# Expert results added into token accumulators in DRAM by scattering DMAs, instead of stored and gathered

### Which function is being tuned?

```python
x = x + L0_xattn(layernorm(x), ctx, ctx)
h = layernorm(x)
combine = (one_hot(tki, 32) * tkw[..., None]).sum(1)        # 8 of 32 experts, weights tkw
g = silu(einsum('th,eih->tei', h, w_gate)); u = einsum('th,eih->tei', h, w_up)
routed = einsum('tei,ehi->th', g * u * combine[:, :, None], w_down)
x = x + routed + (silu(h @ sh_gate.T) * (h @ sh_up.T)) @ sh_down.T
x = x + L1_xattn(layernorm(x), ctx, ctx, mask)
xn = layernorm(x) * gamma + beta
w, idx = top_k(softmax(xn @ router_w.T / TEMP), 2)          # 2 of 8 experts
wdense = sum(one_hot(idx, 8) * w[..., None], -2)
y = einsum('betf,efd->betd', silu(einsum('btd,edf->betf', xn, W1)), W2)
out = x + einsum('bte,betd->btd', wdense, y)
```

### Which lines change?

List rows grow from 256 numbers to 292 (layer 0) and 268 (layer 1): behind a token's row stand its number and its weights for all experts. Results are scaled, and GpSimd adds them by indirect DMAs to the rows of their tokens in DRAM: four accumulators in layer 0, one in layer 1. The first accumulator of layer 0 and the one of layer 1 start from x, the other three from zeros written at the end of the first attention. Layer 1's attention loads four tiles of accumulators for each token tile, and VectorE adds them up. The output is one copy from DRAM to DRAM. `ys`, all gathers, the diagonal matrices and their products, and the tables of result rows are gone.

```diff
 # SyncE
+            def x_load(t, odd):
+                wait(sp, "xsum", t - 1)
+                for k in range(ACCS):
+                    sp.dma_start(xin[odd][:, k, :], acc0[k][bass.ds(t * P, P), :]).then_inc(sem(f"xin{odd}"), 16)
...
+                    if l == 0 and isinstance(i, int) and NT - 3 <= i < NT:
+                        sp.dma_start(acc0[i - NT + 4].rearrange("(r p) d -> p r d", p=P), zeros[:].unsqueeze(1).to_broadcast([P, NT + 1, D])).then_inc(sem("fill"), 16)
...
                         first = load_values(mybir.EngineType.SP, tabs[0], p * 2, 2, E0 * CAP)
                         wait(sp, "ehT_mm0", p - 1)
+                        wait(sp, "ids_c0", p - 1)
+                        wait(sp, "wt_c0", p - 1)
                         for k, r in enumerate(first):
                             sp.dma_start(gat[:, 2 * j + k, :], lists[0][bass.ds(r, P), :]).then_inc(sem(f"hin0_{j}"), 16)
...
                     with sp.Fori(0, n) as q:
                         for j in range(2):
-                            p = q * 2 + j
-                            load(p + 4, j)
-                            row = sp.snap(p * (2 * P))
-                            sp.wait_ge(sem("y_c0"), p + 1)
-                            sp.dma_start(ys[0][bass.ds(row, 2 * P), :].rearrange("(t r) d -> r t d", r=P),
-                                         yo0[j].rearrange("p (t d) -> p t d", d=D)).then_inc(sem(f"y_st0_{j}"), 16)
+                            load(q * 2 + j + 4, j)
...
                         wait(sp, "ehT_mm1", t)
-                        sp.dma_start(gat[:, 0, :], lists[1][bass.ds(r, P), :]).then_inc(sem("hin1"), 16)
+                        wait(sp, "meta1", t)
+                        sp.dma_start(gat1, lists[1][bass.ds(r, P), :]).then_inc(sem("hin1"), 16)
...
                         up_weights(t + 2, 0)
                         load(t + 3)
                         up_weights(t + 2, 1)
-                        row = sp.snap(t * P)
-                        sp.wait_ge(sem("y_c1"), t + 1)
-                        sp.dma_start(ys[1][bass.ds(row, P), :], yo1).then_inc(sem("y_st1"), 16)
...
-            with sp.Fori(0, NT) as t:
-                sp.wait_ge(sem("fin"), t + 1)
-                sp.dma_start(out[bass.ds(t * P, P), :], xr(t)).then_inc(sem("out_st"), 16)
+            sp.dma_start(out.rearrange("(p r) d -> p (r d)", p=P), acc1[0:NT * P, :].rearrange("(p r) d -> p (r d)", p=P)).then_inc(sem("out_st"), 16)
 # GpSimd
+            def ids(p, j, q):
+                pool.wait_ge(sem(f"hin0_{j}"), q * 32 + 32)
+                pool.tensor_tensor(held0[:, 2 * j:2 * j + 2].unsqueeze(2), gat[:, 2 * j:2 * j + 2, D:D + 1].bitcast(U32), zeros[:, 0:2].bitcast(U32).unsqueeze(2), ALU.add).then_inc(sem("ids_c0"), 1)
+                pool.drain()
...
+                with pool.Fori(0, n) as q:
                     for j in range(2):
+                        p = q * 2 + j
+                        pool.wait_ge(sem("y_c0"), p + 1)
+                        pool.tensor_tensor(ids0[:, 2 * j:2 * j + 2], held0[:, 2 * j:2 * j + 2], zeros[:, 0:2].bitcast(U32), ALU.add)
+                        pool.drain()
+                        for k in range(2):
+                            pool.indirect_dma_start(out=acc0[2 * j + k], out_offset=bass.IndirectOffsetOnAxis(ap=ids0[:, 2 * j + k:2 * j + k + 1], axis=0),
+                                                    in_=yo0[j][:, k * D:(k + 1) * D], in_offset=None, compute_op=ALU.add).then_inc(sem(f"y_st0_{j}"), 16)
+                        ids(p + 2, j, q + 1)
+            def meta(t, dst):
+                e = load_values(mybir.EngineType.Pool, tabs[1], t + NTAB[1], 1, E1 - 1)[0]
+                pool.wait_ge(sem("hin1"), t * 16 + 16)
+                pool.tensor_tensor(dst[:, 0:1].bitcast(U32), gat1[:, D:D + 1].bitcast(U32), zeros[:, 0:1].bitcast(U32), ALU.add)
+                return pool.tensor_copy(dst[:, 1:2], gat1[:, bass.ds(e + (D + 1), 1)])
...
+                with pool.Fori(0, n) as t:
+                    pool.wait_ge(sem("y_c1"), t + 1)
+                    pool.tensor_tensor(ids1[:], now1[:, 0:1].bitcast(U32), zeros[:, 0:1].bitcast(U32), ALU.add)
+                    pool.drain()
+                    pool.indirect_dma_start(out=acc1, out_offset=bass.IndirectOffsetOnAxis(ap=ids1[:, 0:1], axis=0),
+                                            in_=yo1, in_offset=None, compute_op=ALU.add).then_inc(sem("y_st1"), 16)
+                    pool.tensor_copy(now1[:].bitcast(U32), nxt1[:].bitcast(U32)).then_inc(sem("now1"), 1)
+                    pool.drain()
+                    meta(t + 2, nxt1).then_inc(sem("meta1"), 1)
 # ScalarE, layer 0 experts
+                def weights(p, j, q, e):
+                    act.wait_ge(sem(f"hin0_{j}"), q * 32 + 32)
+                    wait(act, "y_c0", p - 1)
+                    for k in range(2):
+                        x = copy(wt0[:, 2 * j + k:2 * j + k + 1], gat[:, 2 * j + k, bass.ds(e[k] + (D + 1), 1)])
+                    x.then_inc(sem("wt_c0"), 1)
...
-                        act.wait_ge(sem(f"y_st0_{j}"), q * 16)
-                        copy(yo0[j], ps[6 + j][:]).then_inc(sem("y_c0"), 1)
+                        act.wait_ge(sem(f"y_st0_{j}"), q * 32)
+                        act.wait_ge(sem("wt_c0"), p + 1)
+                        for k in range(2):
+                            x = act.activation(yo0[j][:, k * D:(k + 1) * D], ps[6 + j][:, k * D:(k + 1) * D], ACT.Copy, scale=wt0[:, 2 * j + k:2 * j + k + 1])
+                        x.then_inc(sem("y_c0"), 1)
+                        weights(p + 2, j, q + 1, experts_of(p + 2))
 # VectorE
                     if on[2] and l == 1:
-                        combine(i + 2)
+                        dve.wait_ge(sem(f"xin{odd}"), (half + 2) * (16 * ACCS))
+                        done(dve.tensor_reduce(xr(i + 2), xin[odd][:].rearrange("p a d -> p d a"), AX.X, ALU.add), "xsum")
...
                     dve.wait_ge(sem("ey_mm1_1"), t + 1)
                     dve.wait_ge(sem("y_st1"), t * 16)
-                    dve.tensor_copy(yo1, ps[6][:, 0:D]).then_inc(sem("y_c1"), 1)
+                    dve.wait_ge(sem("meta1"), t + 1)
+                    dve.wait_ge(sem("now1"), t)
+                    dve.tensor_scalar(yo1, ps[6][:, 0:D], now1[:, 1:2], None, ALU.mult).then_inc(sem("y_c1"), 1)
 # TensorE, layer 1 attention
-                        if g == 3 and on[2] and l == 1:
-                            t = i + 2
-                            pe.wait_ge(sem(f"gath0_{odd}"), half * (16 * TOP0) + 2 * 16 * TOP0)
-                            pe.wait_ge(sem("diag"), t + 1)
-                            after(qk_use, qk_last, (on[1], "comb", i + 2))
-                            for k in range(TOP0):
-                                mm = pe.matmul(QK[:, 0:D], diag[:, k, :], gat0[odd][:, k, :], start=k == 0, stop=k == TOP0 - 1)
-                            mm.then_inc(sem("comb_mm"), 1)
```

More of the change, by code:

```diff
@@ L102, in wait @@
                 eng.wait_ge(sem(name), value)
[L105 to L106 removed]
+        ROWS = (ROW0, ROW1)
+        lists = [nc.dram_tensor(f"lists{l}", [e * CAP + P, ROWS[l]], F32, kind="Internal").ap() for l, e in enumerate((E0, E1))]
+        acc0 = [nc.dram_tensor(f"acc0_{a}", [NT * P + P, D], F32, kind="Internal").ap() for a in range(ACCS)]
+        acc1 = nc.dram_tensor("acc1", [NT * P + P, D], F32, kind="Internal").ap()
         x_res = sb("x_res", [P, NT * D])
         arena = sb("arena", [P, max(E0 * XW0, E1 * (KC * I1 + FC * D))])
[L112 removed]
+        at = iter(np.cumsum([E0 * XW0, 4 * KC * D, KC * 4 * P, KC * D, KC * E0, 2 * KC * P, 2 * TAB0, KC * P, KC * 2 * P, Q * ROW0, 4 * D]))
         def behind(n):
@@ L144, in build @@
         kT = sb("kT", [P, KC, 2, P])
-        rows0 = sb("rows0", [P, D])
+        hrows = [sb(f"hrows{j}", [P, ROW0]) for j in range(2)]
+        pad = sb("pad", [P, ROW0])
+        xin = [arena[:, j * ACCS * D:(j + 1) * ACCS * D].rearrange("p (a d) -> p a d", a=ACCS) for j in range(2)]
         vv = sb("vv", [P, H, VW])
@@ L197, in build @@
         two = lambda first, second: (first[:], second)
-        hs = [two(rows0, behind(D)), two(rows0, sact[:])]
         qTs = [two(qT, behind(KC * P).rearrange("p (c t) -> p c t", c=KC)), two(qT, tanh[:].rearrange("p (c t) -> p c t", c=KC))]
[L200 to L205, removed]
+        kTs = [two(kT, behind(KC * 2 * P).rearrange("p (c n t) -> p c n t", c=KC, n=2)), (kT[:], kT1)]
+        gat = behind(Q * ROW0).rearrange("p (q r) -> p q r", q=Q)
+        gat1 = arena[:, 4 * ACCS * D:4 * ACCS * D + ROW1]
         w1h = [arena[:, NT * TOP1 * D + k * KC * 512:][:, 0:KC * 512].rearrange("p (c n) -> p c n", c=KC) for k in range(2)]
         act1T = probsT[:].rearrange("p a h t -> p (a h t)")
-        ypos = sb("ypos", [P, NT * 8], U32)
-        gat1 = arena[:, 0:NT * TOP1 * D].rearrange("p (t d) -> p t d", d=D)
-        ein0 = [gat[:, 4 + 2 * j:6 + 2 * j, :].rearrange("p t d -> p (t d)") for j in range(2)]
+        ein = behind(4 * D)
```

(101 more changed lines are left out.)

110 lines of the change are left out of this document (48 added, 62 removed).

### What did one profiled run look like?

One profiled execution on the slowest core, in us unless ns is written; L12 is line 12 of the kernel. 1 busy time (PEld: TensorE's weight loads), 2 busy tenths in 40 slices (PEclk: granted clock), 3 DMA queues, 4 the chain that ended last, 5 costly groups with the idle time before them and its releaser, 6 DMA issues.

```text
span 1379.0 us, 25439 instructions
## 1 busy us (share of the span) xinstructions
PE 1200.6 (87%) x6796; PEld 1002.6 (73%) x6797; DVE 533.1 (39%) x1848; ACT 587.4 (43%) x1584; POOL 429.0 (31%) x538
## 2 busy tenths in 40 slices
PE   4999999999459999998489999999964999999940
PEld 3777887776248888886368787887753999999940
DVE  1346767756522222222045566666662000000013
ACT  1645556553024444444187667677521222222210
POOL 1005545555610000000656567675331000000036
PEclk9988989997669999999599889999755999999975
DMA  5442333322254444544333323332104556555544
GB/s 212 128 152 97 114 110 114 115 95 85 88 190 154 155 153 153 155 155 141 112 90 108 88 89 115 98 95 89 55 15 127 179 179 189 176 181 179 186 142 140
DMA packets 119664, 179.25 MB, mean 130 GB/s; under 512 B 16192, under 2 KB 84800, under 8 KB 119232
## 3 DMA queue, kind: packets, MB, share of 16 engines
q1 hardware_dynamic: 101376, 134.11, 31.0%
q0 software_dynamic: 15360, 41.96, 9.6%
q10 hardware_dynamic: 2880, 2.62, 0.6%
HBM read 121.36 MB, written 57.28 MB: 130 GB/s over the span
## 4 chain that ended last, share of the span: by engine, by line
PE 77%; POOL 6%; ACT 5%; issue 4%; SPq 3%; DMA 3%; DVE 1%; POOLq 1%; ACTq 0%; DVEq 0%
PE ps L934 32%; PE ps L1142 9%; PE ps L977 9%; PE ps L928 7%; PE ps L965 7%; PE ps L1059 6%; PE ps L1116 5%; PE ps L985 4%; POOL arena L413 2%; ACT arena L570 2%; POOL lists L400 2%; SPq L302 1%; ACT probs L489 1%; SPq L255 1%; ACT probsT L489 1%
## 5 line engine op out<-in xcount | busy, mean ns | idle before, releaser
L391 POOL TENSOR_TENSOR ypos<-yrow,zeros 128x8 uint32<-128x8 uint32 (+1 forms) x17 | 3.7, 215 | 549.1 <-DMA ys<-qT 281.9
L489 ACT ACTIVATE probsT<-ps 128x512 f32<-128x512 f32 x200 | 120.2, 601 | 79.2 <-PE ps L985 41.6
L934 PEld LDWEIGHTS ps<-attnT,arena 128*128 128x128 f32 x1184 | 146.2, 195 | 6.9 <-issue 1.9
L934 PE MATMUL ps<-attnT,arena 128*128 128x128 f32 x1184 | 147.0, 278 | 2.5 <-DMA arena<-in_w 1.5
L965 PEld LDWEIGHTS ps<-vv,probsT 128*128 128x128 f32 x1024 | 132.4, 201 | 21.9 <-issue 19.3
L934 PE MATMUL ps<-arena,gat 128*128 x584 | 140.6, 384 | 0.0
L1142 PE MATMUL ps<-arena,probsT 128*128 x576 | 136.2, 379 | 0.0
L965 PE MATMUL ps<-vv,probsT 128*128 128x17 f32 x1024 | 135.3, 268 | 0.1
L901 DVE COPY qT<-ps 128x256 f32<-128x256 f32 x36 | 15.3, 424 | 258.6 <-PE ps L1142 258.6
L934 PEld LDWEIGHTS ps<-arena,gat 128*128 128x128 f32 x584 | 105.7, 191 | 12.3
L621 ACT ACTIVATE probsT<-ps 128x512 f32<-128x512 f32 x74 | 44.2, 597 | 160.5 <-PE ps L1142 154.6
(11 more groups left out here) (206 smaller groups left out, 2113.6 us busy)
## 6 DMA issues: line engine op xcount, KB each, us to landing
arena<-in_w SPq DMA_DIRECT2D x152, 256.0 KB, 2.8
gat<-lists SPq DMA_DIRECT2D x191, 128.0 KB, 2.0
ys<-probsT SPq DMA_DIRECT2D x72, 256.0 KB, 2.2
arena<-in_we SPq DMA_DIRECT2D x16, 768.0 KB, 4.4
arena<-in_w SPq DMA_DIRECT2D x16, 512.0 KB, 3.7
ys<-zeros SPq DMA_DIRECT2D x39, 128.0 KB, 2.1
ys<-qT SPq DMA_DIRECT2D x36, 128.0 KB, 2.4
ctxk<-in_ctx SPq DMA_DIRECT2D x32, 128.0 KB, 2.3
```

The lines of the kernel that those rows point to most:

```text
L489: return act.activation(dst, src, ACT.Copy)
L934: mm = pe.matmul(dst, lhs(c), rhs(c), start=c == 0, stop=c == KC - 1)
```

### What were the times without the change?

| what | us |
| --- | --- |
| time, median of 3 runs (1372.08 to 1387.34) | 1384.78 |
| the profiled execution: time, span | 1380.95, 1379.0 |
| TensorE busy in the span | 1200.6 (87%) |
| VectorE, ScalarE, GpSimd busy | 533.1, 587.4, 429.0 |
| layer 0 experts: first list load at, last store at (72 pairs) | 396.52, 649.30 |
| one pair in it: TensorE's transposes of list rows begin, the result's copy ends | 501.50, 505.76 |
| one tile of layer 1 experts: store to next store | 1312.53, 1319.78 |
| in that tile: second half of the up products begins, the result's copy ends | 1315.15, 1319.60 |
| last store of a result begins | 1327.02 |
| TensorE busy and granted clock, 420 to 600 us | 178.17 of 180, 1.00 |
| the same, 1100 to 1200 us | 100.00 of 100, 1.00 |
| the same, 800 to 900 us (second attention) | 98.56 of 100, 0.91 |

### What was expected?

TensorE was taken to bound the kernel almost everywhere: 1385 - 118 (savings) + 328 (longer expert loops) + 10 (wider rows, zeros) = 1605 us, range 1500 to 1700. Slower by over 1% had 0.90; about 1280 us if both loops hid behind TensorE.

### Faster or slower?

Slower: a run takes 45.1% more time than it did.

The changed kernel takes 1990.35 us (median of 4 runs, 1972.9 to 2003.26) against 1378.43 us of the kernel before beside it (1363.01 to 1387.34). The ratio is 1.4512, with a 95% interval of 1.4298 to 1.4725. Some executions of a kernel run in a slower state, as the one of 2003.26 us did, and the ratio leaves these out. The forecast of 1605 us had the right sign, but the time lies far above its range of 1500 to 1700 us.

What follows compares the result with a forecast made beforehand.

Steps and rivals of the forecast that it cites:

- the length of layer 1's loop: Layer 1 experts: one tile's loop through GpSimd takes 12.2 us against 7.25; 36 tiles cost 178 us more.
- the length of layer 0's: Layer 0 experts: a pair takes 5.6 us against 3.5 before; 72 pairs cost 150 us more.
- the savings in the second attention: Second attention: without the combination 16 steps save 70 us, and a start not waiting for gathers saves 15 us.
- a longer loop that reaches TensorE: Both expert stages: list loads wait for GpSimd, which first issues an earlier result's scatters; 328 us added.
- GpSimd's share: Layer 1, one tile: GpSimd's part of the loop, 3.3 us.
- TensorE's share: Layer 1, one tile: up, transpose and down on TensorE, 4.5 us.
- a lower clock during the waits: While TensorE waits, a lower clock may cost some more; no figure given.
- Issue and landing: Layer 1, one tile: 1.6 us to issue and 2.8 us to land.
- the ring: Layer 0, two pairs: 3.9 us on GpSimd, about 1 issue, 2.0 landing, 4.4 to the result copied; 11.3 us.
- 33 us come back at the end: End of the kernel: one copy replaces 32 gathers; of 50 us after the last result, 33 are saved.
- wider rows and the zeros in the first attention: Wider list rows and 6.7 MB of zeros written in the first attention may cost 10 us.

### Why was the prediction right in its sign and wrong in its size?

The expert stages work through lists of token rows, in layer 0 by pairs of tiles of 128 rows, in layer 1 by single tiles. The main cause of the loss is that a list load now waits for GpSimd, and GpSimd sets the load's condition only after it has scattered the present result. In layer 1 the up weights stand behind that load on SyncE. A tile went from 7.25 to 17.11 us, the stage by 345 us. With nothing but the token number and weight set aside ahead of the wait for the result, the kernel took 1685.98 us instead of 1990.35 us, and a tile 8.55 us. With both halves of the weights issued ahead of the load, and nothing else changed, a tile took 12.10 us. So the sign and the mechanism were forecast; the time fell outside the range because three terms of the sum were wrong: the length of layer 1's loop, the length of layer 0's, and the savings in the second attention.

Point by point:

- That both expert stages get a longer loop that reaches TensorE: right. It was read from the order of waits in the new code, not from any busy time. The busy time of GpSimd is only 31% of the span after the change.
- Layer 1's tile was forecast at 12.2 us, 178 us in all, and took 17.11 us, 345 us in all. The mechanism was right, two terms were too small. GpSimd's share, taken as 3.3 us from indirect DMAs that gather, was 5.7 us: the adding scatter takes 1.58 us, the copy behind it 0.76 us, and 2.57 us more pass until the next operation starts. TensorE's share, taken at the full clock as 4.5 us, was 6.7 us: its granted clock was 0.79 over the stage, and the 16 up products after each wait took 3.78 us instead of 1.95. The forecast named a lower clock during the waits, but gave it no figure. Issue and landing were forecast at 4.4 us and took 4.6 in the tile read.
- In one tile of layer 1 the granted clock was 0.50, the lower level, in the 16 products right behind TensorE's wait of 7.60 us, and 1.00 in the next 16. The Trainium skill, "TensorE: Matmul & The Clock Gate", section "HAM oscillation — how this bites in real kernels", describes a kernel in which each wait for a transfer sends TensorE back to the lower clock. This trace agrees: 3.78 us right behind the wait, 1.95 us for the next 16.
- Layer 0's pair was forecast at 5.6 us, 150 us in all, and took 7.39 us, 284 us in all. The step that failed is the one that took the ring (result, GpSimd, list load, next result) for the only limit, with 3.9 us on GpSimd for a pair. The ring took 14.1 us for two pairs, not 11.3: 4.8 us on GpSimd, 3.4 us until TensorE's transposes start, 5.9 us to the next result (taken as 4.4 us; the rows before have 4.26). And GpSimd's own turn came to 6.95 us a pair. With the token numbers read ahead of the wait for a result the pair took 6.50 us, with scatters that write instead of adding (the sum over experts is then left out) 6.80 us, with both 4.57 us; the stage then took 326 us instead of 526. It still took 84 us more than before, with GpSimd's own turn at 4.58 us a pair.
- That the second attention gains 70 us without the products that combined the experts' results, and 15 us at its start: wrong in its first and larger part. The stretch between the expert stages grew by 9 us. Its start did get 14 us shorter, but 15 steps of attention got 17 us longer (298.1 to 315.1 us), and the part behind them 6 us. The step subtracted the products' time and kept the clock. The granted clock fell from 0.91 to 0.65 at the same busy time of TensorE (98% in 100 us of either kernel), over the 15 steps from 0.89 to 0.65. Eight products of the old size put back in every step, with a result that nobody reads, brought it to 0.93 and made the stretch 31 us shorter. So it was the missing products that lowered the clock; what about them holds it up, no run shows, nor what the stage would take without them at the full clock.
- That 33 us come back at the end: right; 35 us came back. One copy lands in 9.7 us.
- That wider rows and the zeros in the first attention cost 10 us: it was 4 us there. But a list load of 146 KB lands in 2.6 us where one of 128 KB took 2.0, and that stands in the ring. About a third of that goes with the wider rows: with scatters that write instead of adding the load of 146 KB landed in 2.2 us.

In sum: the two loops cost 301 us more than forecast, the second attention kept 94 us that it should have given, and the ends differ by 8 us the other way. That is the 387 us between the forecast change of 220 us and the 606.9 us of the profile.

### What carries over to other kernels?

When a buffer gets a new reader, ask on which engine that reader stands and what the engine waits for ahead of it: read what frees the buffer first, and then wait for the result. Here that order alone was 304 us. A load that waits for a slow partner also holds back every load issued behind it on its queue. And products taken away from a stage may cost more than they save where the granted clock falls with them, as here from 0.91 to 0.65, so a gain on TensorE should be priced at the clock of the stage that is left.

### What did the runs show that was not expected?

- An indirect DMA that adds takes GpSimd 1.56 us against 0.96 us for one that writes, makes the small operation behind it take 0.78 us instead of 0.21 and the gap after that 2.28 us instead of 1.50, and lands in 3.8 us instead of 2.4. List loads beside it landed in 2.6 us instead of 2.2. The Trainium skill, "DMA: Bandwidth & Descriptors", section "SWDGE vs HWDGE vs iDMA", ties adding during a DMA to GpSimd; the kernel here is built so, and no run tried another engine.
- More work made a stage faster: 15 steps of attention took 288.2 us with eight additional dense products in each, 315.1 us without, at granted clocks of 0.92 and 0.65.
- Two limits can hide each other: 0.9 and 0.6 us a pair for each removed alone, 2.8 us for both.
